# Factor times weights made inside the first step, and the second value operand's zeros written by POOL

## What was changed

PE makes the factor times weights behind the second embedding product of step 0, ahead of that step's row transposes, where it was the first thing of step 1. ScalarE's part is split: the copy of the transposed factor comes before the square root of step 0, and the two copies of the product behind it. The four memsets of `v_bd[1]` go from VectorE's step 1 to GpSimd's preparation, behind the memsets of `k_bd[1]` and before its gathers for chunk 2.

```diff
--- before.py
+++ after.py
@@ -504,6 +504,8 @@
                 pool.memset(prob_t[:, half, :, :, :, :], 0.0).then_inc(s_pt_zero, 1)
             for n in range(4):
                 pool.memset(k_bd[1][:, 16 * n:16 * n + 16, :], 0.0).then_inc(s_zero1, 1)
+            for n in range(4):
+                pool.memset(v_bd[1][:, 16 * n:16 * n + 16, :], 0.0).then_inc(s_zero1, 1)
 
             def store_qkv(c, n):
 
@@ -719,8 +721,6 @@
                     if proj:
                         project(c - 1, 1 - cp, n)
 
-                if c == 1:
-                    factor_times_weights()
                 if front:
                     rows_transpose(c, cp, 0)
                 if attend:
@@ -738,6 +738,8 @@
                     wo_product(1, 1)
                 if front:
                     embed(c, 1)
+                if c == 0:
+                    factor_times_weights()
                 proj_half(1)
                 proj_half(2)
                 if attend:
@@ -933,10 +935,12 @@
                 sc.activation(xaT[:, cp, :, :].rearrange("p j t -> p (j t)"), bank[1][:, 0:2 * P], ACT.Identity
                               ).then_inc(s_xT_sb, 1)
 
-            def factor_times_weights():
+            def factor_transposed():
                 sc.wait_ge(s_b_T, 1)
                 sc.activation(b_midT.rearrange("p h r -> p (h r)"), att_ps[:, 0, 0:NH2 * P], ACT.Identity
                               ).then_inc(s_b_T_sb, 1)
+
+            def factor_weighted():
                 sc.wait_ge(s_bw, 1)
                 sc.activation(bw_sb[:, 0:2 * E], att_ps[:, 1, 0:2 * E], ACT.Identity).then_inc(s_bw_sb, 1)
                 sc.activation(bw_sb[:, 2 * E:3 * E], att_ps[:, 2, 0:E], ACT.Identity).then_inc(s_bw_sb, 1)
@@ -1027,8 +1029,12 @@
                 bias_half(3)
                 if attend:
                     prob_t_copy(c - LAG, 1 - cp, 1)
+                if c == 0:
+                    factor_transposed()
                 if front:
                     root(c)
+                if c == 0:
+                    factor_weighted()
                 if is_last(c):
                     root2(0, 0)
                 bias_half(4)
@@ -1203,9 +1209,6 @@
             def dve_step(c, cp, front, proj, attend):
                 if front:
                     rowsT_copy(c, 0)
-                if c == 1:
-                    for part in range(4):
-                        dve.memset(v_bd[1][:, part * 16:part * 16 + 16, :], 0.0).then_inc(s_zero1, 1)
                 if attend:
                     less_max(c - LAG, 1 - cp, 0)
                 if front:
```

## What the kernel has to compute

```python
h = A[x] @ B                                   # 8192 tokens here as rows of 64 (RANK), E = 256
n = layernorm(h)
Q, K, V = (n @ W.T + b for W, b in ((Wq, bq), (Wk, bk), (Wv, bv)))
# attention as the kernel lays it out, then
h = h + attn @ Wo.T + bo
n2 = layernorm(h)
...
out = h + expert_choice_ffn(n2)                # 48 experts, each takes its best tokens
```

## Where the time went without the edit

| what | value |
|---|---|
| median of 3 executions | 637.01 us |
| profiled execution | 635.14 us, span 633.3 us |
| PE busy | 518.2 us (82%) |
| DVE busy | 309.4 us (49%) |
| ACT busy | 274.5 us (43%) |
| POOL busy | 235.6 us (37%) |
| mean granted TensorE clock | 0.924 |

### Its profile

The page is one execution under the profiler, slowest core; times in us unless marked ns, Lnnn a source line. Parts: engine busy times, 40 slices in busy tenths (PEclk is TensorE's granted clock), DMA queues, the critical chain, the costliest instruction groups (busy, mean ns, idle before and its releaser), DMA issues.

```text
span 633.3 us, 14853 instructions
## 1 busy us (share of the span) xinstructions
PE 518.2 (82%) x5314; PEld 426.4 (67%) x5314; DVE 309.4 (49%) x827; ACT 274.5 (43%) x628; POOL 235.6 (37%) x248
## 2 busy tenths in 40 slices
PE   2578898898898688998000799999999999999993
PEld 0324567576676576665000699999999999999992
DVE  6321654746633455778998334333433333343431
ACT  1333767767776244454100244443443444434441
POOL 7735442542311121333000434544444444435422
PEclk9965999999998899999655699999999999999997
DMA  3248846547546413676997169999999999983222
GB/s 101 52 143 235 189 116 186 159 118 193 156 122 163 93 55 116 216 231 194 347 387 266 53 201 281 302 281 283 288 283 288 284 296 288 290 232 51 42 27 25
DMA packets 115826, 120.85 MB, mean 191 GB/s; under 512 B 58688, under 2 KB 79040, under 8 KB 115776
## 3 DMA queue, kind: packets, MB, share of 16 engines
q1 hardware_dynamic: 100352, 90.25, 45.9%
q0 software_dynamic: 15424, 29.90, 19.6%
HBM read 88.66 MB, written 31.46 MB: 190 GB/s over the span
## 4 chain that ended last, share of the span: by engine, by line
PE 76%; DVE 12%; ACT 5%; issue 4%; DMA 1%; POOLq 0%; POOL 0%; DVEq 0%; ACTq 0%
PE att_ps L842 27%; PE att_ps L693 9%; PE proj_ps L855 7%; PE att_ps L673 7%; PE proj_ps L713 5%; PE proj_ps L655 4%; DVE y_t L1280 3%; PE bank L622 3%; PE bank L832 3%; ACT prob_t L971 2%; PE att_ps L779 2%; PE proj_ps L863 2%; PE bank L876 2%; ACT big L951 1%; PE att_ps L702 1%
## 5 line engine op out<-in xcount | busy, mean ns | idle before, releaser
L842 PE MATMUL att_ps<-work,big 128*128 128x128 f32 x1536 | 188.8, 277 | 0.0
L842 PEld LDWEIGHTS att_ps<-work,big 128*128 128x128 f32 x1536 | 182.6, 193 | 1.4 <-issue 0.2
L1093 ACT ACTIVATE work<-att_ps,y_t 128x128 f32<-128x128 f32 x384 | 109.4, 368 | 149.8 <-PE att_ps L842 149.8
L593 POOL DMA_INDIRECT out<-work,y_t x48 | 76.0, 1583 | 133.8 <-DVE work L1383 44.6
L579 POOL DMA_INDIRECT work<-xn_dram,y_t x48 | 47.5, 989 | 73.0 <-DVE y_t L1341 55.2
L1370 DVE TENSOR_SCALAR work<-proj_ps,y_t 128x128 f32<-128x128 f32 x96 | 29.3, 347 | 92.5 <-PE proj_ps L855 92.5
L511 POOL DMA_DIRECT2D qkv_dram<-big x48 | 26.9, 560 | 108.8 <-ACT big L951 54.9
L693 PE MATMUL att_ps<-big,prob_t 128*32 128x64 f32 x1024 | 53.8, 386 | 14.8 <-ACT prob_t L971 14.8
L693 PEld LDWEIGHTS att_ps<-big,prob_t 128*32 128x32 f32 x1024 | 47.7, 148 | 20.8 <-issue 11.2
L1378 DVE TENSOR_SCALAR work<-proj_ps,y_t 128x256 f32<-128x256 f32 x48 | 23.2, 484 | 62.7 <-PE proj_ps L863 46.4
L855 PE MATMUL proj_ps<-work,big 128*64 128x128 f32 x768 | 52.5, 279 | 0.0
(11 more groups left out here) (155 smaller groups left out, 669.6 us busy)
## 6 DMA issues: line engine op xcount, KB each, us to landing
big<-W SPq DMA_DIRECT2D x48, 1024.0 KB, 6.2
qkv_dram<-big POOLq DMA_DIRECT2D x48, 256.0 KB, 3.0
big<-qkv_dram SPq DMA_DIRECT2D x192, 64.0 KB, 3.1
big<-W SPq DMA_DIRECT2D x48, 256.0 KB, 7.8
work<-h_dram SPq DMA_DIRECT2D x16, 256.0 KB, 3.0
out<-work SPq DMA_DIRECT2D x16, 256.0 KB, 3.0
xn_dram<-work SPq DMA_DIRECT2D x16, 256.0 KB, 2.2
h_dram<-work POOLq DMA_DIRECT2D x28, 128.0 KB, 3.3
```

The source lines that it names most:

```text
L593: pool.indirect_dma_start(out=out, out_offset=bass.IndirectOffsetOnAxis(ap=rows, axis=0), in_=y_sb[:, e % 4, :], in_offset=None, compute_o ...
L842: last = pe.matmul(h_bank[2 * k + half][:, q * P:(q + 1) * P], w1[:, h, ss, mh * P:(mh + 1) * P], xgT[:, k, h * P:(h + 1) * P], start=(h = ...
L1093: last = sc.activation(act[:, k, n, :], h_bank[2 * k + half][:, q * P:(q + 1) * P], ACT.Gelu, bias=b1_sb[:, bass.ds(e * SUB * MH + n, 1)])
```

## A guess before measuring

The prediction took the chain of waits between engines in the first 35 us as the bound. Gains of 2.4 plus 0 to 2.4, likeliest near 3.8 us, gave 637.0 - 3.8 = 633.2 us, range 631.0 to 636.0.

## Timing with the edit

Run time went down by 1.3%.

The kernel with the change takes 629.04 us (median of 4 executions, 627.49 to 629.16) and the kernel before, run beside it, 637.43 us (636.16 to 638.97). The ratio is 0.9871, with a 95% interval of 0.9849 to 0.9894: 8.4 us faster by the medians. The forecast was 633.2 us with a range of 631.0 to 636.0, so the direction was right and the gain more than twice what was expected.

What follows compares the result with a forecast made beforehand.

Steps and rivals of the forecast that it cites:

- The memsets' direct part: In step 1, VectorE's statistics follow the copy of h at once, without the four memsets between: 2.4 us gained.
- The products' direct part: Factor transposes and products leave the head of step 1 on PE, so step 1 starts 0.9 to 2.4 us earlier.
- the forecast's fast case: The moved factor products run at the earlier rate (4.60 us), end at 23.2, and step 1 starts at 23.9 us.
- the slow case: The twelve factor products take 6.2 us at the slow clock, end at 24.8, and step 1 starts at 25.5 us.
- The feared loss of 1 us: If the slow clock lasts through the next embedding product on PE, about 1 us of the gain is lost again.
- the clock's term: PE's slow clock could only cost: about 1 us on the next embedding product, or a slower kernel near 640.5 us.
- its way to a slower kernel: PE stays slow through the projections of steps 1 and 2, late gathers delay stores: near 640.5 us; chance of slower 0.07.
- GpSimd had room: Four more memsets of about 0.9 us move GpSimd's gathers to about 25.1 to 29.8 us; nothing on the chain waits.

## Looking back

### Why the prediction was too small

**What it said.** It forecast 3.8 us of gain: 2.4 from taking the memsets off VectorE's list in step 1, 0.9 to 2.4 from making the factor products in step 0, and up to 1 us of that lost again to TensorE's slow clock. Measured were 8.4 us (637.43 to 629.04, ratio 0.9871).

**The main cause of the result** is that the change shortens the chain of waits in the first 28 us by 4.6 us, and that this also keeps PE at its full clock for more of the next two steps, for 3.0 us more in the two executions that were traced. The second embedding product of step 1 begins at 27.75 us instead of 32.37, and from there to the first attention scores the same work takes 23.93 us instead of 26.96, with a granted clock of 0.89 and 0.61 in steps 1 and 2 instead of 0.67 and 0.50 (1.00 is 2.4 GHz, 0.50 is 1.2 GHz).

**The memsets' direct part was right.** Forecast 2.4 us; with the memsets alone moved, the product that waits for the statistics began 2.3 us earlier (30.05 us for 32.37). It was right not to count all 4.1 us of memsets (27.11 to 31.25 us): the copy of h that the statistics also need ended at 28.77, and only the 2.4 us behind it were a wait for the memsets.

**The products' direct part was at the top of its range.** Forecast 0.9 to 2.4 us; in the profile of the whole change step 1 began 2.3 us earlier (24.03 for 26.35), and with the products alone moved the later product began 2.4 us earlier. That is the forecast's fast case, and yet the products ran at the slow clock: none of their twelve instructions (six products) took less than 634 ns, where the fastest before took 379. The top of the range was reached because the slow case was priced too high, by 1.5 us. The products took 5.49 us slow and not 6.2, they began at 18.39 and not 18.6, and step 1 began 0.15 us behind their end and not 0.7, so at 24.03 and not 25.5. The feared loss of 1 us on the next embedding product did not come; it took 1.13 us, as at the full clock before.

**The step that failed is the clock's term.** The prediction let the clock only take: as a loss of up to 1 us, and as its way to a slower kernel, with "shorter bursts with gaps after the shift". The gap was in the kernel before. Its second embedding product of step 1 followed 3.16 us without PE work and took 2.08 us, where the one 5 us earlier had taken 1.12, and the memsets were what made that gap. Removing them leaves 0.85 us idle, and the product takes 1.13. This term of the sum should have stood at about +3 us by these two traces: 0.95 for the product and 0.53 for each of four groups of projections. Of it 2.0 us lie in step 1 and 1.0 in step 2. With it the sum is 7.6 us, the difference of the two spans. The clock still falls in the kernel after, at 34.2 us where it had fallen at 32.3, though by then no wait of PE had been longer than 0.85 us since step 1 began. Closing the gap put the fall off, behind the product and four groups of projections.

**That it is the idle stretch and not the memsets themselves** is shown by filling it. The kernel before with five useless products of 256 columns on PE in that stretch ran faster, at a ratio of 0.9966 (0.9942 to 0.9989): the embedding product took 1.12 us, and the time from it to step 2 was 8.19 us instead of 10.32. With the factor products moved to step 0 and the memsets left on VectorE, the kernel took 633.95 us and the granted clock of step 1 fell to 0.52; with the same filler added it took 631.34 us, at 0.88. In the two traces with the idle stretch the clock fell within 0.4 us of that product's start; in the four in which it was gone or filled the fall came 5.6 to 7.4 us behind the start. The Trainium skill, in "TensorE: Matmul & The Clock Gate", section "HAM oscillation — how this bites in real kernels", states that a PE that waits between bursts of matmuls falls back to half its clock and starts the next burst slow. The traces here agree, with 2.08 us behind 3.16 us of idling against 1.13 behind 0.85.

**GpSimd had room, as forecast.** Its second set of memsets ended at 24.94 us, and its first store of step 1 started at 29.80, the same time as before, though the data for it was ready earlier. The chain did not wait for it: the first scores came 7.65 us earlier.

**What stays open.** The two spans differ by 7.6 us and the medians by 8.4. Single executions of one kernel spread over 1.7 to 6.2 us, and only one of each has a trace; the traced one of the kernel before took 635.14 us, 2.2 less than the median of 19 others, and that of the whole change 627.49, 1.6 less than its median. So the split into 4.6 and 3.0 us is that of two executions. How much clock the idle stretch costs is not settled either. Behind the same 3.16 us of idling, the work from that product to the first scores took 0.7 us longer with the products alone moved than in the kernel before, where two groups of projections ran fast again. The first scores of the kernel with the products alone moved came 1.7 us earlier in the traces, against 3.4 us by the medians. From the first scores to the end the traces of the six kernels took 574.0 to 577.0 us, without a pattern that the edits explain. Nor is it shown what puts the two full-clock groups (1.0 us) into step 2. They came in the whole change and in the kernel with moved products and filler, and not in the other traces, two of which had no long idle stretch either.

### What to carry to other kernels

When a change removes a wait of TensorE, look at the duration of the matmuls right behind that wait. If they run slower than the same matmuls elsewhere in the trace, closing the gap can also give back clock, and on a chain of short matmuls that can be worth more than the wait itself: here up to 3.0 us beside the 2.3 us of the wait. Give that term a wide range, since the clock can fall again later: here 2.0 us of it came from step 1 and 1.0 from a part of step 2 that is not explained. In a pipeline's filling phase, work that fits where an engine idles anyway is worth moving even when it is small, and useless matmuls in a gap are a cheap way to test whether the clock is at stake.

### What the runs showed of the hardware that was not expected

- Adding work to PE made a kernel faster: ten instructions, 2.32 us of PE time, for a ratio of 0.9966.
- The clock fell without a long idle stretch as well: at 34.2 us in the kernel after, behind groups of projections of 0.70 us with waits of 0.79 us between them. It rose again at 44.4 us, after ten microseconds at half speed in which PE's longest completed wait was 0.39 us, and fell again at 47.8.
- In the first 20 us the record of the granted clock reads 1.00, and yet the 512-column embedding product took 2.05 us there, the same as at a granted clock of 0.50 later, and 1.13 at 25 us. In that stretch the durations tell the speed and the record does not.
- The same six factor products took 4.33, 4.54, 4.60, 5.18, 5.25 and 5.49 us in the traces of the six kernels. In the last of them every instruction took 634 ns or more, and in the others the fastest took 379 to 397, so PE did not turn fast at the same point of the twelve instructions each time. "TensorE: Matmul & The Clock Gate" of the Trainium skill, in "Part 1: The HAM clock gate", says that the number of slow matmuls at a start changes between runs of one kernel. The durations here agree with that as far as they go, since no kernel here has two traces.
- VectorE's statistics took 0.75 us for two at 18.09 us, while GpSimd wrote zeros, and 0.75 us at 26.48 us, while it did not.
